# A hybrid layer on eight cores: new order of the weight folds, the LoRA copies and the small chains

**Profiler page.** How to read it: one execution, slowest core, us unless ns; L and a number is a source line. 1 busy time by engine, 2 the same in 40 slices (tenths; PEclk the granted TensorE clock), 3 DMA queues, 4 the chain that set the end, 5 groups by cost and what they waited for, 6 DMA issues and landing times.

```text
span 119.7 us, 1992 instructions; the slowest of 8 cores (116.5 to 119.7 us)
## 1 busy us (share of the span) xinstructions
PE 107.5 (90%) x642; PEld 91.9 (77%) x642; DVE 82.4 (69%) x296; ACT 67.8 (57%) x176; POOL 42.3 (35%) x88
## 2 busy tenths in 40 slices
PE   6938999998999999479999697899899999999990
PEld 6937988877768878268988586795777899999790
DVE  1966815099997848960848999983855878778361
ACT  4000413679593353685889596824349877878710
POOL 6432176000000917453475271901336134421400
PEclk9997559999999999967999999999999999999999
DMA  1799999997000000000000000000000000000112
GB/s 11 131 316 363 308 266 368 308 337 268 17 0 0 0 0 3 8 0 0 3 0 0 0 5 0 0 0 0 0 0 0 5 0 3 0 0 5 41 45 90
DMA packets 3998, 8.68 MB, mean 73 GB/s; under 512 B 586, under 2 KB 1108, under 8 KB 3732
## 3 DMA queue, kind: packets, MB, share of 16 engines
q1 hardware_dynamic: 3988, 8.56, 22.8%
HBM read 8.03 MB, written 0.52 MB: 71 GB/s over the span
## 4 chain that ended last, share of the span: by engine, by line
PE 65%; DVE 11%; ACT 6%; DMA 6%; POOL 5%; issue 3%; SPq 1%; POOLq 0%; DVEq 0%
DMA WFOLD<-w_fold 6%; PE XA L619 4%; PE A L351 4%; PE T L548 4%; PE A L363 4%; POOL rstd L940 3%; PE BB L573 3%; PE BB L561 3%; PE A L469 3%; PE T L351 3%; PE BB L351 3%; PE BB L577 2%; PE BB L634 2%; PE BB L415 2%; DVE small L1079 2%
## 5 line engine op out<-in xcount | busy, mean ns | idle before, releaser
L940 POOL TENSOR_TENSOR rstd<-ss,mhalf 128x1 f32<-128x1 f32 x24 | 14.6, 623 | 27.6 <-ACT SQ L807 27.5
L934 POOL TENSOR_TENSOR rstd<-ve,mhalf 128x1 f32<-128x1 f32 x16 | 9.3, 596 | 37.1 <-ACT NRM L734 31.3
L830 ACT ACTIVATE G<-T,vec,gam 128x256 f32<-128x256 f32 x24 | 12.2, 560 | 4.4 <-PE T L548 4.4
L548 PE MATMUL T<-ident,NRM 128*128 128x128 f32 x48 | 9.8, 302 | 2.0 <-ACT NRM L815 1.8
L548 PEld LDWEIGHTS T<-ident,NRM 128*128 128x128 f32 x48 | 5.1, 144 | 5.4 <-ACT NRM L815 4.9
L1056 DVE TENSOR_SCALAR NRM<-X,nmean,rstd 128x256 f32<-128x256 f32 x12 | 5.8, 490 | 4.5 <-POOL rstd L934 4.1
L734 ACT ACTIVATE NRM<-X,sbias 128x256 f32<-128x256 f32 x12 | 6.0, 506 | 4.2 <-DVE sbias L1038 4.2
L363 PE MATMUL A<-W,HH 128*128 128x256 f32 x40 | 7.1, 294 | 1.0 <-DVE HH L1331 1.0
L1025 DVE CAST GH<-G 128x256 fp32r<-128x256 f32 x20 | 5.7, 292 | 3.2 <-ACT G L830 3.0
L929 POOL TENSOR_TENSOR W<-WF,W 128x512 fp32r<-128x512 f32 x6 | 7.7, 1287 | 0.0
L1321 DVE SCALAR_TENSOR_TENSOR HL<-BB,vec,HH 128x256 fp32r<-128x256 f32 x8 | 3.9, 484 | 5.6 <-ACT HH L824 5.4
(11 more groups left out here) (263 smaller groups left out, 299.2 us busy)
## 6 DMA issues: line engine op xcount, KB each, us to landing
QI<-q SPq DMA_DIRECT2D x6, 256.0 KB, 14.8
WF<-scales SPq DMA_DIRECT2D x6, 256.0 KB, 14.9
BN<-lru_b SPq DMA_DIRECT2D x1, 1024.0 KB, 11.2
CT<-lru_c SPq DMA_DIRECT2D x1, 1024.0 KB, 13.6
X<-x SPq DMA_DIRECT2D x2, 256.0 KB, 6.8
WFOLD<-w_fold SPq DMA_DIRECT2D x1, 512.0 KB, 7.6
WGATE<-w_gates SPq DMA_DIRECT2D x1, 512.0 KB, 8.6
WP<-w_p SPq DMA_DIRECT2D x2, 256.0 KB, 8.6
```

The source lines that it names most:

```text
L548: ins = pe.transpose(T[:, c, (t % TPP) * P:(t % TPP + 1) * P], NRM[:, t, c * P:(c + 1) * P], ident[:])
L830: act.activation(G[j][:, c], T[:, c, 0:PT], ACT.Gelu, scale=gam[:, b, c:c + 1], bias=col(V_BET + b, c)).then_inc(g_done, 1)
L934: pool.tensor_tensor(rstd[:, t:t + 1], ve[:, t:t + 1], mhalf[:], ALU.pow).then_inc(ln_rstd, 1)
L940: pool.tensor_tensor(rstd[:, t:t + 1], ss[:, t:t + 1], mhalf[:], ALU.pow).then_inc(ff_rstd, 1)
```

**Timings so far.**

| what | us |
|---|---|
| median of 3 runs | 121.58 (121.07 to 123.13) |
| the profiled execution, its own time | 121.51 |
| span of its slowest core, core 0 | 119.7 |
| spans of the 8 cores | 116.5 to 119.7 |
| PE busy, core 0 | 107.5 (90%) |
| DVE busy, core 0 | 82.4 (69%) |
| ACT busy, core 0 | 67.8 (57%) |
| POOL busy, core 0 | 42.3 (35%) |
| share of the chain that ended last: PE, DVE, ACT, POOL | 65%, 11%, 6%, 5% |

**Task.**

```python
def _L0_attn_a_ref(x, ...):                       # gated linear recurrence
    x1 = gelu(einsum('bsd,hd->bsh', x, Wp1) + bp1)
    x2 = einsum('bsd,hd->bsh', x, Wp2) + bp2
    x2 = relu(einsum('bsh,oh->bso', x2, conv_w) + conv_b)
    x2 = _rglru(x2, Wa, ba, Wx, bx, Lam)          # sigmoid gates, then a scan over the tokens
    return einsum('bsh,dh->bsd', x1 * x2, Wp3) + bp3

def _L0_attn_b_ref(u, x_re, x_im, ...):           # one step of a complex state-space layer
    lam = exp(-exp(nu_log)) * exp(1j * exp(theta_log)); gammas = exp(gamma_log)
    y = 2.0 * Re(C @ (lam * x_state + gammas * (B @ u))) + D @ u

def _L0_ffn_ref(h, ...):                          # three blocks of two quantised LoRA layers
    for blk in range(3):
        y = qlora_linear(h, 2 * blk)              # weight: (q / 7.5 - 1) * scale, plus lb @ la
        y = gelu(layernorm(y) * gamma + beta)
        h = qlora_linear(y, 2 * blk + 1) + h
    return h

x = x + attn_a(norm(x)); x = x + ffn(norm(x)); x = x + attn_b(norm(x)); x = x + ffn(norm(x))
```

**Patch.** The first pair of `x` is loaded before the vectors. The add that ends the convolution bias comes before the last steps of the two exponential chains. The DVE list puts whole weight 0 behind the scans and whole weights 1 to 3 behind the second norm. TensorE makes all four first LoRA products behind `project1` and the last two together behind `project3`; `fold_lru(0, 1)` comes after `project3(1)`, `fold_lru(1, 0)` after the first turning of the norm. ScalarE copies LoRA products 3, 2, 4, 5 (before: 3, 4, 5), splits weight 2 after the first feed-forward norms and no more before the first squares, and dequantises weights 4 and 5 before the squares of the second norm. All of `lru_chain` is issued beside layer (0, 0) and two steps of `state_chain` beside (0, 1).

```diff
 NEARLY = 2
+COPIED = (3, 2, 4, 5)
 BY_POOL = (4, 5)
...
         LORA = sb("LORA", [P, 2, 2, D])
-        LO = [sb(f"LO{i}", [P, KC, D]) for i in range(3, NLIN)]
+        LO = {i: sb(f"LO{i}", [P, KC, D]) for i in COPIED}
         QI = [sb(f"QI{i}", [P, KC, D], I32) for i in range(NLIN)]
...
-            return (XB[:], flat3(T[:, 0]), flat3(T[:, 1]), flat3(B[0]), flat3(B[1]), XB[:])[i]
+            return (XB[:], flat3(T[:, 0]), flat3(T[:, 1]), flat3(B[0]), flat3(B[1]), flat3(T[:, 1]))[i]
...
+            pair(0)
             sy.dma_start(vec[:], vec_d).then_inc(ld["vec"], 16)
-            pair(0)
             sy.dma_start(WFOLD[:], wfold_d).then_inc(ld["fold"], 16)
...
                     elif i == NLIN - 1:
-                        pe.wait_ge(wf_done, 1)
+                        pe.wait_ge(lo_copied, COPIED.index(2) + 1)
                 for c in range(KC):
...
                     elif r == LN2:
-                        pe.wait_ge(lo_copied, 2)
+                        pe.wait_ge(lo_copied, COPIED.index(4) + 1)
                     elif r == LN3:
...
                 elif (use, b, j) == (0, 0, 1):
-                    pe.wait_ge((lru_done, lo_copied)[i], (1, 3)[i])
+                    pe.wait_ge((lru_done, wf_done)[i], 1)
                 elif b == 0:
...
                                 if use == 0:
-                                    pe.wait_ge(wf_done, 3)
+                                    pe.wait_ge(wf_done, 2)
+                                    pe.wait_ge(lo_copied, len(COPIED))
                                 else:
...
             gate_x(1)
-            lora(range(NLO))
             project1(0)
             project1(1)
-            lora((NLO,))
+            lora(range(NLO))
             fold_lru(0, 0)
             project3(0)
+            project3(1)
+            lora(range(NLO, NLIN))
             fold_lru(0, 1)
-            project3(1)
+            turn_norm(LN2, 0)
             fold_lru(1, 0)
-            turn_norm(LN2, 0)
-            lora((NLIN - 1,))
...
                 act.wait_ge(lora_mm, i + 1)
-                act.activation(LO[i - 3][:], lora_bank(i), ACT.Identity).then_inc(lo_copied, 1)
+                act.activation(LO[i][:], lora_bank(i), ACT.Identity).then_inc(lo_copied, 1)
...
                 gelu_branch(j)
-            lora_copy(3)
-            lora_copy(4)
+            for i in COPIED[:2]:
+                lora_copy(i)
+            for i in BY_POOL:
+                dequant(i)
             ln_squares(LN2, 0)
-            dequant(4)
+            for i in COPIED[2:]:
+                lora_copy(i)
             for c in range(KC):
...
             ln_squares(LN2, 1)
-            lora_copy(5)
-            dequant(5)
-            weight_high(2)
             act.wait_ge(bias_sum, 1)
...
                         if (use, b, j) == (0, 0, 0):
-                            for i in range(TPP):
-                                h_start_high(LN2, 1, i)
-                                ff_norms(use, b, j, (i,))
+                            ff_norms(use, b, j)
+                            weight_high(2)
+                            for c in range(KC):
+                                h_start_high(LN2, 1, c)
                         else:
...
             reduce_angles()
+            scale_weight(4)
             ln_rstds(LN2, 0)
-            scale_weight(4)
+            scale_weight(5)
             ln_rstds(LN2, 1)
-            scale_weight(5)
...
                 factor = 1.0 if i in BY_POOL else 1.0 / 7.5
-                if i < 3:
+                if i in COPIED:
+                    dve.wait_ge(lo_copied, COPIED.index(i) + 1)
+                else:
                     dve.wait_ge(lora_mm, i + 1)
-                else:
-                    dve.wait_ge(lo_copied, i - 2)
-                added = lora_bank(i) if i < 3 else LO[i - 3][:]
+                added = LO[i][:] if i in COPIED else lora_bank(i)
                 if i % 2:
...
             ln_norms(LN1, 1)
+            dve.wait_ge(bconv_mm, 1)
+            dve.tensor_tensor(bconv[:], B[1][:, 0:KC], vec[:, V_CONVB * KC:(V_CONVB + 1) * KC], ALU.add).then_inc(bconv_done, 1)
             for _ in range(NS):
...
                 beside(decay_chain, 1)
-            dve.wait_ge(bconv_mm, 1)
-            dve.tensor_tensor(bconv[:], B[1][:, 0:KC], vec[:, V_CONVB * KC:(V_CONVB + 1) * KC], ALU.add).then_inc(bconv_done, 1)
             dve.wait_ge(bconv_done, 1)
...
             scale_b(0)
+            scale_b(1)
+            scale_weight(0)
             gated(0)
-            scale_b(1)
             decay_squared(0)
...
             dve.tensor_copy(identr[:], ident[:])
-            scale_weight(0)
             chains(6)
...
             decay_squared(1)
+            scale_weight(1)
+            gated_input(0, 0)
+            scan(0, 0)
+            gated_input(0, 1)
+            scan(0, 1)
+            gated_input(1, 0)
+            product(0, 0)
+            gated_input(1, 1)
+            product(0, 1)
+            scan(1, 0)
+            scan(1, 1)
+            for c in range(KC):
+                add_to_x(a_tiles, (p3_mm, 0), 0, 0, (c,))
+                product(1, c)
+            ln_stats(LN2, 0)
+            scale_weight(2)
+            add_to_x(a_tiles, (p3_mm, 0), 0, 1, (0,))
+            ln_norms(LN2, 0)
+            add_to_x(a_tiles, (p3_mm, 0), 0, 1, (1,))
+            ln_stats(LN2, 1)
             whole_weight(0)
-            for c in range(KC):
-                gated_input(0, c)
-            for c in range(KC):
-                scan(0, c)
-            gated_input(1, 0)
-            for c in range(KC):
-                product(0, c)
-            gated_input(1, 1)
-            scan(1, 0)
-            add_to_x(a_tiles, (p3_mm, 0), 0, 0, (0,))
-            scan(1, 1)
-            add_to_x(a_tiles, (p3_mm, 0), 0, 0, (1,))
-            ln_stats(LN2, 0)
-            for c in range(KC):
-                product(1, c)
-            scale_weight(1)
-            ln_norms(LN2, 0)
-            add_to_x(a_tiles, (p3_mm, 0), 0, 1)
-            ln_stats(LN2, 1)
+            ln_norms(LN2, 1)
             whole_weight(1)
-            ln_norms(LN2, 1)
-            scale_weight(2)
             whole_weight(2)
             scale_weight(3)
+            whole_weight(3)
             lru_weight()
-            whole_weight(3)
             dve.wait_ge(bias_sum, 1)
...
                     whole_weight(4 + j)
-                beside(lru_chain, (0, 4, 8, 8, NS, 0)[2 * b + j])
-                if (b, j) == (2, 0):
+                if (b, j) == (0, 0):
+                    beside(lru_chain, NS)
+                if (b, j) == (0, 1):
                     beside(state_chain, 2)
...
             ffn_layers(0, weights_beside)

```

**Predicted.** The prediction took TensorE to bound most of the span. It summed 2.3 us from layer 0, 1.6 from block 1 and 0 from the front to 3.9, rounded down to 3.7: 117.9 us, range 116.2 to 120.4.

**After the run.** The kernel now needs 3.6% less time.

The changed kernel takes 116.98 us (median of 4 runs, 116.32 to 117.62), the kernel before 121.45 us in the same comparison. The ratio is 0.9637 with a 95% interval of 0.9576 to 0.9699: it is faster by 3.0 to 4.2%. In the profiled execution the spans of the 8 cores are 113.4 to 114.9 us, where they were 116.5 to 119.7. The mean span fell from 118.1 to 114.5 us.

The account below looks back on a forecast made before the run.

Parts of the forecast that it names:

- The front (bias first, copies, fold order) I count as 0: Ahead of the feed-forward layers: no gain, as TensorE is full there and new waits for the scans offset shorter LoRA groups.
- 3 us plus about 1 us in layer 0: First feed-forward layer: transposes end 3 us sooner with the split behind the norms; about 1 us less low-clock matmul time.
- Not all of it arrives, 1.7 us go back: Start of block 1: the next layer's parts wait for VectorE's one-piece chain, leaving about 2.3 of the 4 us.
- the case against me: Later weights 0 to 3 delay layer 0, the chain ends near 58 us, TensorE's clock falls; about 121.5 us.
- Block 1 gives 1.6 us: Block 1: with the chain gone, TensorE's waits of 0.99 and 0.65 us for VectorE's parts vanish, another 1.6 us.

**Why the prediction was right in its time and wrong in its sum.**

The forecast was 117.9 us, in a range of 116.2 to 120.4, and the kernel took 116.98. The sum behind the forecast was 2.3 us from the first feed-forward layer, called layer 0 here (4 gained by moving ScalarE's split of a weight from in front of the layer's squares, 1.7 given back to the state-space layer's chain of small VectorE steps), 1.6 us from the layers behind it (block 1, which the chain leaves), and 0 from the front, which is all ahead of the feed-forward layers. Most of the measured gain came from the part that the sum set to 0.

**The main cause.** The add that ends the convolution bias, one VectorE operation of 0.15 us, was moved ahead of the last small steps of two chains. That edit alone, on the kernel before, gave a ratio of 0.9681 (0.9639 to 0.9722); with that edit alone taken back from the changed kernel, the rest of the change gave 0.9918 (0.9876 to 0.9961); the whole change is 0.9637. On seven of eight cores TensorE no longer waits 1.2 to 1.6 us for the add, and on three of them it no longer runs the next sixteen products at a mean clock near 0.67, which made them 1.7 us longer (5.2 against 3.5 us). With the edit alone the mean span fell by 3.0 us: 2.1 in the front, and 1.0 in layer 0, where fewer cores fell to the low clock; that last part is unexplained and partly chance.

**"The front (bias first, copies, fold order) I count as 0": failed.** For the stretch from the first gate to the first feed-forward layer it was right, 24.9 us before and 25.0 after, and for the reason given: TensorE's work there shrank by 0.8 us (busy 24.2 us before and 23.4 after, on every core), and two new waits, 0.71 us for ScalarE's GELU and 0.88 us for VectorE's products behind the scans, took the place of one of 0.61 us. For the bias it was wrong. The reading came from one core, core 0, on which the weight of the convolution's folding landed late (its products started at 9.33 us; on the other cores at 7.1 to 8.7), and there the last transposes ended behind the add, so that no gap was to be seen. On core 7 the gap is 1.60 us. The page's own row of clocks is low from about 9 to 18 us, and the prediction has no term for it. Over all cores the front gave 2.2 us in the mean; core 0's share of that (4.0 us, its weight came 1.4 us earlier in the second profile) is partly chance.

**"3 us plus about 1 us in layer 0": right in kind, but divided wrongly.** The stretch from the layer's start to its second linear fell by 3.4 us (11.0 to 7.6). The waits gave less than counted: the last transpose ended 2.0 us sooner behind the layer's start (6.0 us against 8.0) and not 3, because TensorE then waits for the state-space weight, 5.1 us behind that start, a limit that the prediction does not have. The low clock gave more: with the bias edit alone the four cores that kept full clock took 9.3 us here, with the old waits, so of the 3.4 us 1.7 were the clock. The cause was told too simply as well. I named ScalarE's split of weight 2 in front of the squares; with the split put back (and the chain spread again) the stretch grew by 0.4 us only, since there VectorE has weight 2 ready 0.75 us sooner, GpSimd's first row factor takes 0.54 us and not 1.00, and the norms no longer take turns with two copies. With the split moved behind the two norms on top of the bias edit, and VectorE's old order of the weights, it was 7.6 us as well.

**"Not all of it arrives, 1.7 us go back": right mechanism, mis-sized by 2.6 us.** The change issues the whole chain in one piece beside the first feed-forward layer, and the next stretch, up to the second pair's layer of the next block, grew by 4.3 us in the mean. The sum let the chain run for 5.2 us, and it ran for 5.9 (47.90 to 53.81 on core 7). More important, VectorE was needed sooner, 3.7 us before it was free and not 2.5: ScalarE finished the high part at 50.00, and VectorE began the low part at 53.73. On the two cores that kept full clock the stretch took 9.9 us, 3.2 more than the mean before (6.7), where 1.7 were counted. And I named a lower clock behind such a wait only in the case against me: on the other six cores the pause of 2.95 us was followed by 4.6 us at a mean clock of 0.63 to 0.69, which is 1.4 us more on each, 1.1 in the mean of all. With the chain spread again as before, this stretch fell from 11.0 to 6.6 us, and the ratio from 0.9637 to 0.9413.

**"Block 1 gives 1.6 us": right, too small.** It gave 2.3 us. The two waits that I added up (0.99 and 0.65 us) are all of the idle time: with the chain spread again TensorE is idle for 1.6 of 12.5 us in this stretch. The other 0.6 us lie in matmuls that the profile shows as busy, most of them behind the two waits: there the next eight products start over 1.22 us (60.74 to 61.96 on core 7), where eight take 0.96 us with the chain in one piece (68.60 to 69.56).

So the feed-forward half of the change gave 1.4 us in place of 3.9 (3.4 and 2.3 gained and 0.1 in the stretch behind, 4.3 lost, with rounding), the front 2.2 in place of 0; together 3.6 us of the mean span. The slowest core's span in the two profiled runs fell more, by 4.8 us, and the median time by 4.5. Two errors of opposite sign, 2.5 us too much in the feed-forward layers and 2.2 too little in the front, put the time inside the range: that it came so near is luck.

What stays open: why the same pause is followed by a low clock on some cores and not on others. The runs show only that it varies from core to core and run to run.

**What to carry to other kernels.**

Look for the shortest operations that release the busiest engine, and put them first in their engine's list: an operation of 0.15 us behind twenty others cost 3% here. Read a pause on several cores before it is counted as hidden, and price it with the granted clock of the stretch that follows, not by its length alone. Before an idle gap is filled with a dependent chain, ask how long the gap will be after the rest of the change: here the 4.23 us of idle time that the chain was to fill had shrunk to 2.06 us (VectorE's wait with the chain spread again), and the chain is 5.9 us long, so spreading it was better by 2 points.

**What the runs showed of the hardware that was not expected.**

A VectorE operation on 4 elements per partition, usually 0.16 us, took 1.21 us in the state-space layer's chain; it began at 50.02, just after GpSimd had begun this subtraction (GpSimd's timeline of the changed kernel, core 7):

```profile
49.94 1.27 POOL L931 TENSOR_TENSOR W<-WF,W 128x512 fp32r<-128x512 f32 x1
```

The two end within 0.02 us of each other. It fits the Trainium skill, page "SBUF — State Buffer", section "Who interferes with whom", by which a VectorE instruction with two SBUF inputs contends with a GpSimd instruction that reads SBUF. No run here took GpSimd's operation away, so for this case it stays a reading of the trace.

In the kernel before, a pause of TensorE as short as 1.2 us, with narrow products and a few transposes ahead of it, was followed by a low clock on three cores (5.2 us for work of 3.5), while pauses of 1.6 us on four others were followed by none. The length of the pause did not decide it: with the bias add put back in the changed kernel all eight cores had a pause of 1.5 to 1.6 us at this place, and five of them the low clock behind it. In the kernel before, cores stood at mean clocks of 0.957 to 0.986; with both long pauses gone (bias add first, chain spread, layer 0 freed) all eight stood at 0.996 to 1.0 and had spans within 0.5 us of each other.
